# Attention scores of a vision tower: products that contract one head's 64 rows, in two row strips

## What was changed

The position table and the keys lose their zero halves. A product contracts the 64 rows of one head (`par`), so the two heads of a pair use the upper and the lower 64 rows of TensorE, and each writes to a bank of its own. The position products now take 128 tokens at once as the stationary operand, the content products still 32. ScalarE copies a key chunk in one instruction where it took two; VectorE adds the position constant bank by bank after one wait, and the order of the score blocks changes from pairs to heads.

```diff
-            pool.memset(sb["rk"][:], 0.0).then_inc(zeroed, 1)
-            pool.memset(sb["kT"][:], 0.0).then_inc(zeroed, 1)
...
-            def position_scores(g, bank):
-
-                if bank == 0:
-                    hold_until(pe, [(s["qk_ready"], 2 * DC * g + DC),
-                                    (s["logits_read"], g)], pe_passed)
+            def position_scores(g):
+
+                hold_until(pe, [(s["qk_ready"], 2 * DC * g + DC),
+                                (s["logits_read"], g)], pe_passed)
                 for t in range(TPG):
-                    for n in (2 * bank, 2 * bank + 1):
-                        at = (t * 2 + n % 2) * 2 * IMAGES
-                        for q in range(QUADS):
-                            toks = slice(t * P + q * IMAGES, t * P + (q + 1) * IMAGES)
-                            last = pe.matmul(bd_ps[q * IMAGES:(q + 1) * IMAGES, bank, at:at + 2 * IMAGES], qT[:, n, toks],
-                                             sb["rk"][:, n, :, :].rearrange("p a r -> p (a r)"), start=True, stop=True)
+                    for n in range(PAIRS):
+                        at = (t * PAIRS + n) * IMAGES
+                        for par in range(2):
+                            rows = slice(par * DH, (par + 1) * DH)
+                            last = pe.matmul(bd_ps[:, par, at:at + IMAGES], qT[rows, n, t * P:(t + 1) * P], sb["rk"][rows, n, :],
+                                             start=True, stop=True)
                 last.then_inc(s["bd_mm"], 1)
...
-            def content_scores(g, bank):
-
-                if bank == 0:
-                    pe.wait_ge(s["qk_ready"], 2 * DC * g + 2 * DC)
+            def content_scores(g):
+
+                hold_until(pe, [(s["qk_ready"], 2 * DC * g + 2 * DC)], pe_passed)
                 for t in range(TPG):
-                    for n in (2 * bank, 2 * bank + 1):
-                        at = (t * 2 + n % 2) * 2 * IMAGES
+                    for n in range(PAIRS):
+                        at = (t * PAIRS + n) * IMAGES
                         for q in range(QUADS):
                             toks = slice(t * P + q * IMAGES, t * P + (q + 1) * IMAGES)
-                            last = pe.matmul(ac_ps[q * IMAGES:(q + 1) * IMAGES, bank, at:at + 2 * IMAGES]
-                                             .rearrange("p (a j) -> p a j", a=2), qT[:, n, toks], kT[:, n, :, toks],
-                                             start=True, stop=True)
+                            for par in range(2):
+                                rows = slice(par * DH, (par + 1) * DH)
+                                last = pe.matmul(ac_ps[q * IMAGES:(q + 1) * IMAGES, par, at:at + IMAGES], qT[rows, n, toks],
+                                                 kT[rows, n, toks], start=True, stop=True)
                 last.then_inc(s["ac_mm"], 1)
...
-                    for par in range(2):
-                        rows = slice(par * DH, (par + 1) * DH)
-                        last = act.activation(kT[rows, e - DC, par, :], turn_ps[rows, e % 2, 0:GTOK], ACT.Identity,
-                                              bias=sb["qkv_b"][rows, e:e + 1], scale=qkv_down[rows])
+                    last = act.activation(kT[:, e - DC, :], turn_ps[:, e % 2, 0:GTOK], ACT.Identity, bias=sb["qkv_b"][:, e:e + 1], scale=qkv_down)
...
-                for bank in range(2):
-                    dve.wait_ge(s["bd_mm"], 2 * g + bank + 1)
-                    ins = dve.tensor_add(bd[:].rearrange("p r (b t h) -> p b t h r", b=2, t=TPG)[:, bank],
-                                         bd_ps[:, bank, 0:GTOK].rearrange("p (t h r) -> p t h r", t=TPG, h=PAIRS),
-                                         sb["bd_const"][:, 2 * bank:2 * bank + 2, :, :].rearrange("p n a r -> p (n a) r")
-                                         .unsqueeze(1).broadcast_to([P, TPG, PAIRS, IMAGES]))
+                dve.wait_ge(s["bd_mm"], g + 1)
+                for par in range(2):
+                    ins = dve.tensor_add(bd[:].rearrange("p r (a t n) -> p a t n r", a=2, t=TPG)[:, par],
+                                         bd_ps[:, par, 0:GTOK].rearrange("p (t n r) -> p t n r", t=TPG, n=PAIRS),
+                                         sb["bd_const"][:, :, par, :].unsqueeze(1).broadcast_to([P, TPG, PAIRS, IMAGES]))
                 ins.then_inc(s["bd_ready"], 1)
```

More of the change, by code:

```diff
@@ L114, in prepare @@
             sem(n) for n in ("mean_mm", "mean_taken", "out_turn_mm", "out_turns", "fold_mm"))
-        beta_summed, projected, rk_ready, gap_ready, gap_mm, prep_done, zeroed = (
-            sem(n) for n in ("beta_summed", "projected", "rk_ready", "gap_ready", "gap_mm", "prep_done", "zeroed"))
+        beta_summed, projected, rk_ready, gap_ready, gap_mm, prep_done = (
+            sem(n) for n in ("beta_summed", "projected", "rk_ready", "gap_ready", "gap_mm", "prep_done"))
         block = ctx.enter_context(nc.Block())
@@ L160, in _ @@
             dve.wait_ge(projected, 1)
-            dve.wait_ge(zeroed, 4)
-            for par in range(2):
-                rows = slice(par * DH, (par + 1) * DH)
-                dve.tensor_copy(sb["rk"][rows, :, par, :], proj_ps[rows, 1, 0:DC * IMAGES].rearrange("p (c r) -> p c r", c=DC)
-                                ).then_inc(rk_ready, 1)
+            dve.tensor_copy(sb["rk"][:], proj_ps[:, 1, 0:DC * IMAGES].rearrange("p (c r) -> p c r", c=DC)).then_inc(rk_ready, 1)
             def magnitude(out, x):
@@ L257, in _ @@
             pool.memset(sb["ones"][:], 1.0).then_inc(ones_set, 1)
-            pool.memset(sb["half"][:], -0.5).then_inc(zeroed, 1)
-            pool.memset(sb["rk"][:], 0.0).then_inc(zeroed, 1)
-            pool.memset(sb["kT"][:], 0.0).then_inc(zeroed, 1)
-            pool.memset(sb["probsT"][:], 0.0).then_inc(zeroed, 1)
+            pool.memset(sb["half"][:], -0.5)
+            pool.memset(sb["probsT"][:], 0.0)
         @block.tensor
@@ L285, in _ @@
             pe.wait_ge(gap_ready, 1)
-            pe.wait_ge(rk_ready, 2)
+            pe.wait_ge(rk_ready, 1)
             for par in range(2):
@@ L290, in _ @@
                     last = multiply(gap_ps[:, par, n * IMAGES:(n + 1) * IMAGES], gap_cols[rows, n, :],
-                                    sb["rk"][rows, n, par, :], True, True)
+                                    sb["rk"][rows, n, :], True, True)
             last.then_inc(gap_mm, 1)
@@ L527, in attend @@
                         for t in range(TPG):
-                            blk = ((c // 2 * TPG + t) * 2 + c % 2) * 2 + par
+                            blk = (par * TPG + t) * PAIRS + c
                             last = pe.matmul(attn_bank(c)[par * DH:(par + 1) * DH, t * P:(t + 1) * P],
@@ L553, in step @@
                     query_key(i, e)
-                position_scores(i, 0)
-                position_scores(i, 1)
+                position_scores(i)
                 query_key(i, DC + 1)
@@ L559, in step @@
                 values(i, (0,))
-                content_scores(i, 0)
-                content_scores(i, 1)
+                content_scores(i)
                 values(i, (1, 2))
@@ L766, in position_scores @@
                 wait(dve, s["sum_ready"], g)
-                for bank in range(2):
-                    dve.wait_ge(s["bd_mm"], 2 * g + bank + 1)
-                    ins = dve.tensor_add(bd[:].rearrange("p r (b t h) -> p b t h r", b=2, t=TPG)[:, bank],
-                                         bd_ps[:, bank, 0:GTOK].rearrange("p (t h r) -> p t h r", t=TPG, h=PAIRS),
-                                         sb["bd_const"][:, 2 * bank:2 * bank + 2, :, :].rearrange("p n a r -> p (n a) r")
-                                         .unsqueeze(1).broadcast_to([P, TPG, PAIRS, IMAGES]))
+                dve.wait_ge(s["bd_mm"], g + 1)
[3 more added lines that the diff above has]
+                                         sb["bd_const"][:, :, par, :].unsqueeze(1).broadcast_to([P, TPG, PAIRS, IMAGES]))
                 ins.then_inc(s["bd_ready"], 1)
             def scores_max(g):
-                dve.wait_ge(s["ac_mm"], 2 * g + 2)
+                dve.wait_ge(s["ac_mm"], g + 1)
                 dve.wait_ge(s["bd_shifted"], 16 * QUADS * g + 16 * QUADS)
@@ L1428, in build @@
             hold(first, "out_scale", [P, 1])
-            hold(first, "rk", [P, PAIRS, 2, IMAGES])
+            hold(first, "rk", [P, PAIRS, IMAGES])
             hold(first, "bd_const", [P, PAIRS, 2, IMAGES])
-            hold(first, "kT", [P, PAIRS, 2, GTOK])
+            hold(first, "kT", [P, PAIRS, GTOK])
             hold(first, "qkv_b", [P, 3 * DC])
```

## The computation

```python
heads = jnp.einsum('ibd,ed->ibe', wn, Wqkv)
q_h, k_h, v_h = jnp.split(heads, 3, axis=-1)      # 8 heads of 64
r_k = jnp.einsum('rd,ed->re', r, Wr).reshape(qlen, N_HEAD, D_HEAD)
AC = jnp.einsum('ibnd,jbnd->ijbn', q_h + r_w_bias, k_h)
BD = _rel_shift(jnp.einsum('ibnd,jnd->ijbn', q_h + r_r_bias, r_k))
attn_score = (AC + BD) * scale
attn_prob = jax.nn.softmax(attn_score, axis=1)
```

## Where the time went without the edit

| | before |
|---|---|
| time, median of 3 runs | 3270.84 us (3269.67 to 3272.19) |
| profiled execution, its own time | 3270.31 us |
| its span | 3268.5 us |
| mean granted TensorE clock | 0.985 |
| TensorE products busy | 3152.3 us, 96% |
| TensorE weight loads busy | 1983.7 us, 61% |
| VectorE busy | 1991.5 us, 61% |
| ScalarE busy | 1261.5 us, 39% |
| GpSimd busy | 1062.1 us, 32% |

### Its profile

The page is one execution under the profiler, slowest core; times in us unless marked ns, Lnnn a source line. Parts: engine busy times, 40 slices in busy tenths (PEclk is TensorE's granted clock), DMA queues, the critical chain, the costliest instruction groups (busy, mean ns, idle before and its releaser), DMA issues. The chain is left out here.

```text
span 3268.5 us, 76735 instructions
## 1 busy us (share of the span) xinstructions
PE 3152.3 (96%) x29568; PEld 1983.7 (61%) x29568; DVE 1991.5 (61%) x3378; ACT 1261.5 (39%) x2043; POOL 1062.1 (32%) x1878
## 2 busy tenths in 40 slices
PE   4999999999999999999999999999999858999998
PEld 4666666666666666666666666666666544555554
DVE  4465565555565655655565656556555596777776
ACT  2434344443434344443434343444434262222221
POOL 1122222222122222222222222222221235776776
PEclk8999999999999999999999999999999979999999
DMA  4213131222223131212222131213222105247222
GB/s 160 80 70 110 67 105 67 105 77 95 95 77 114 67 105 67 105 71 101 80 92 102 70 115 67 105 67 105 72 100 81 59 33 200 57 151 263 70 62 67
DMA packets 148617, 306.81 MB, mean 94 GB/s; under 512 B 37628, under 2 KB 38396, under 8 KB 146144
## 3 DMA queue, kind: packets, MB, share of 16 engines
q1 hardware_dynamic: 109152, 253.68, 22.2%
q0 software_dynamic: 39424, 52.57, 5.1%
HBM read 213.45 MB, written 178.96 MB: 120 GB/s over the span
## 5 line engine op out<-in xcount | busy, mean ns | idle before, releaser
L412 PE MATMUL turn_ps<-wT_hi,qkv_hi_sb 128*128 128x384 f16 x1536 | 502.5, 327 | 3.5 <-DVE wT_lo L726 1.2
L413 PE MATMUL turn_ps<-wT_lo,qkv_hi_sb 128*128 128x384 f16 x1536 | 502.0, 327 | 0.0
L414 PE MATMUL turn_ps<-wT_hi,qkv_lo_sb 128*128 128x384 f16 x1536 | 501.5, 327 | 0.0
L412 PE MATMUL wide_ps<-tok_hi_sb,x_hi 128*128 128x512 f32 x864 | 356.2, 412 | 10.3 <-DVE x_lo L707 10.3
L707 DVE TENSOR_TENSOR x_lo<-x_raw_sb,x_hi 128x768 fp32r<-128x768 f32 x144 | 139.8, 972 | 343.2 <-ACT x_hi L589 343.2
L414 PE MATMUL wide_ps<-tok_hi_sb,x_lo 128*128 128x512 f32 x864 | 341.7, 395 | 0.0
L413 PE MATMUL wide_ps<-tok_lo_sb,x_hi 128*128 128x512 f32 x864 | 341.6, 395 | 0.0
L610 ACT ACTIVATE kT_sb<-turn_ps,qkv_b_sb,down_sb 64x384 f32<-64x384 f32 x384 | 256.4, 668 | 110.7 <-PE turn_ps L414 106.8
L921 POOL TENSOR_TENSOR kept<-coef,xf_sb 128x3 f32<-128x3 f32 x48 | 9.2, 192 | 849.6 <-DVE xf_sb L762 849.6
L1330 PE MATMUL prod<-w_hi_sb,xT_hi 128*128 128x512 f16 x704 | 267.4, 380 | 0.2 <-DVE xT_lo L1282 0.2
L1331 PE MATMUL prod<-w_lo_sb,xT_hi 128*128 128x512 f16 x704 | 267.3, 380 | 0.0
(11 more groups left out here) (218 smaller groups left out, 6204.4 us busy)
## 6 DMA issues: line engine op xcount, KB each, us to landing
x_raw_sb<-in_patches SPq DMA_DIRECT2D x144, 384.0 KB, 5.3
token_rows<-xf_sb SPq DMA_DIRECT2D x48, 774.0 KB, 5.9
token_rows<-resid_sb SPq DMA_DIRECT2D x48, 768.0 KB, 3.6
out_rows<-resid_sb SPq DMA_DIRECT2D x48, 768.0 KB, 4.1
shift_scratch<-bd SPq DMA_DIRECT2D x48, 384.0 KB, 2.4
bd<-shift_scratch SPq DMA_DIRECT2D x192, 96.0 KB, 2.2
piece<-in_expert_pieces SPq DMA_DIRECT2D x48, 341.5 KB, 3.2
w_raw_sb<-in_expert_wT SPq DMA_DIRECT2D x16, 1024.0 KB, 6.2
```

The costliest lines, as they stand in the source:

```text
L412: pe.matmul(out, a_hi, b_hi, start=first, stop=False)
L413: pe.matmul(out, a_hi, b_lo, start=False, stop=False)
L414: return pe.matmul(out, a_lo, b_hi, start=False, stop=last)
```

## Expected

The prediction took TensorE to bound the stage, with loads or issue setting its score passes: doubling both in 48 groups gave +142 us, less a quarter for row-strip overlap +106 us, hence 3375 us, range 3290 to 3450 us.

## Timing with the edit

New time over old: 1.0298, so slower.

The changed kernel takes 3369.32 us, the median of 4 runs (3363.28 to 3373.57), against 3271.27 us for the kernel before in the same comparison: a ratio of 1.0298 (95% interval 1.0283 to 1.0314), 98 us slower.

A forecast was written before the change was run, and what follows sets the result against it.

The forecast's parts named there:

- TensorE bounds the stage: Score passes: TensorE is busy 96% of the span, so each added microsecond counts 48 times; halved ScalarE copies give nothing.
- the loads or the rate of issue: Both score passes before the change: taken to set the 15 ns per instruction, 1.48 us a pass, rather than streaming.
- Each pass doubles: Position and content passes: cost goes with columns loaded, 3072 before and 6144 after, +142 us in 48 groups.
- a quarter off: Both passes: the two row strips may overlap in part, leaving +2.2 us in a group, +106 us.
- The transposes: 128 columns wide, 0.11 to 0.12 us each; this would make the position pass 5.5 us, but was set aside.
- the gate's pace: Content pass: even at four instructions in about 0.045 us, it takes 2.1 us, +0.7 us.
- the sum: Both passes doubled in 48 groups, less a quarter for row-strip overlap: +2.2 us in a group, +106 us.
- The content term: Content pass in each of 48 groups: doubles with columns loaded and instructions, less a quarter, +1.11 us.
- the position term: Position pass in each of 48 groups: doubles with columns loaded, less a quarter, +1.11 us.
- The way to a faster kernel: Row strips side by side: content pass 1.5 us, position pass 0.8 us, saving 34 us, 3237 us; chance of faster 0.12.

## Afterwards

### Why the prediction came near the time, and where its steps failed

The main cause of the outcome: the position pass went from 1.48 to 2.80 us in each of 48 groups, since each of its float32 instructions now has 128 stationary columns to load, and that load takes 112 ns. That is 63 of the 98 us. With the position products alone put back the kernel took 3289.28 us, 80 us less, as half-clock stretches behind the pass and part of the stalls went too. The prediction had 3375 us (3290 to 3450) and slower, and 3369.32 us was measured. The nearness is in part luck.

- *TensorE bounds the stage, so each microsecond in its passes counts 48 times, and ScalarE's saved copies give nothing.* Right. TensorE is busy for 96% before and after; ScalarE's busy time fell by 138 us and the kernel became slower.
- *Before, the loads or the rate of issue bound the passes, not the streaming.* Wrong. By the starts in the trace, four instructions on four column strips ran side by side in rounds of 56 ns (a strip is the group of rows or of columns of TensorE that an instruction uses, a round one instruction on each strip in use). With all products of one row strip ahead of the other's, four content instructions, with 32 moving columns in place of 64 and 32 stationary ones as before, took 34 ns on four column strips. So the streaming of 64 moving float32 columns set the round of 56 ns, and the split took that bound away; another came in its place.
- *Each pass doubles because it loads 6144 columns where it loaded 3072.* The size fits the position pass (+1.32 us, where the doubling gave +1.48 us, and +1.11 us with a quarter off), the reason doesn't. Loading the same 6144 columns in pieces of 64 took 1.54 us, in pieces of 32 took 1.75 us. And 128 columns at a time over all 128 rows, 3072 in total, took 2.63 us. What counts is the load of one instruction: 112 ns for 128 columns, with 64 rows or with 128, and a round of 59 ns with 64 columns. The page "TensorE: Matmul & The Clock Gate" of the Trainium skill, section "LDWEIGHTS (loading the stationary operand)", has the load go with the columns and not with the contracted rows, at columns / 1.2 ns; an estimate from that is 107 ns for 128 columns. The 112 ns measured, the same over 64 and over 128 rows, agree with it.
- *The transposes, 128 columns wide, need 0.11 to 0.12 us each, which would make the position pass 5.5 us; that is their own pace and doesn't count here.* Wrong to set aside. One instruction with 128 stationary columns did take 112 ns; 48 of them on two row strips side by side make 24 x 112 ns = 2.7 us, near the 2.80 us measured.
- *The two row strips overlap in part, so a quarter comes off.* Wrong. They overlapped in full: with all products of one strip ahead of those of the other, the position pass took 5.05 us at full clock and not 2.80 us. The Trainium skill's page "TensorEngine Tiling (Array Packing)", section "Key Properties", says that different tiles can load weights and multiply in parallel; the runs agree, for row and for column strips, as long as neighbours in the program lie on different strips.
- *The content pass grows by at least 0.7 us, by the gate's pace.* This term was the most mis-sized: the sum had +1.11 us for it, and it grew by 0.28 us. With 32 columns on either side 192 instructions come at two for each 17 ns, so the gate's pace of four in 45 ns was no floor for an instruction. What set the gate's pace was not tested.
- *What the sum left out.* Seven groups with 3.4 us at half clock after the position pass, 12 us; stalls on issue inside the content pass of the first and second group, with the clock at half behind them, another 12 us. The content term had 40 us too much in 48 groups; these 24 us and 10 us that the position term had too little nearly made up for it. That is the luck.

With the measured sizes: (1.32 + 0.28) x 48 = 77 us for the passes (75 by the length of the usual group), and 24 us for clock and stalls, 99 us in all for a measured 98.

The way to a faster kernel that the prediction named, strips side by side and a content pass that stays at 1.5 us, had the mechanism half right. The strips did work side by side, but a load of 128 columns (112 ns) is far longer than the streaming of 32 moving ones, so the position pass couldn't fall to 0.8 us. Even the best split form measured, 64 stationary columns on two row and two column strips, took 1.54 us for the position pass and 3288.68 us for the kernel, with the content pass at 1.76 us.

What stays open: why the changed kernel has half-clock stretches behind the position pass in every sixth to eighth group, in nearly every third with the content products put back, and in none with 128 stationary columns over all rows, a pass of nearly the same time; and why two small instructions take 17 ns after the first few came 6.7 ns apart. The cause of the stalls on issue is open too. Every kernel here that has 192 content instructions in a group has such a stall of 1.1 to 4.2 us in its first or second group, not always in the content pass; the kernel before and the one with the content products put back have none there.

### What to carry to other kernels

Cost a pass of small float32 products as rounds: a round is one instruction on each strip in use; instructions on different strips that follow each other run side by side, and a round takes the largest of three: one instruction's load (112 ns for 128 stationary columns here), one instruction's streaming (56 ns for 64 moving columns), and 8.3 ns times the instructions of the round (192 small ones came at two for each 17 ns). Taking the zeros out halved the moving columns and doubled the stationary columns to load in total. Streaming had bound the passes, and still none got faster: the load took its place with 128 or 64 stationary columns, and the number of instructions with 32. Alternate strips in the innermost loop, and keep the stationary side of an instruction no wider than what its moving side can hide.

### What the runs showed of the hardware that was not expected

- Loading 128 float32 columns takes 112 ns over 64 rows or over 128 rows; two row strips load at the same time (48 instructions in 2.80 us, and 5.05 us at full clock once they don't alternate).
- With 32 stationary and 32 moving columns an instruction costs 8.3 ns by the starts (9 ns over the whole pass, 1.75 us for 192), in either order of the heads. So with 32 on either side, four column strips of one row strip are as fast as eight strips.
- The granted clock can fall to half behind a position pass although the profile shows TensorE busy all the time: in the 7th group of the changed kernel for 2.90 of 2.90 us around the pass, and for 7.00 of 7.00 us ahead of it. With the pass of 2.80 us on 64 rows that came in 8 of 48 groups for 3.4 us, about 1.7 us lost each time; with the pass of over 5 us on one row strip in every group, for 3.4 to 10.2 us; with the pass of 2.63 us over all rows in none.
